# Twelve attention and feed-forward layers on one core: ternary weights made inside the cross-attention stage ahead, rows and context read in place, and small biases computed on GpSimd

### Which function is being tuned?

```python
x = _layernorm(x + _L0_xattn_ref(x, ctx_2048, ...))   # q int8 per head, 16 heads of 16, softmax over 64 context rows
x = _layernorm(x + _L1_ffn_ref(x, ...))
x = _layernorm(x + _L2_attn_ref(x, ...))
x = _layernorm(x + _L2_xattn_ref(x, ctx_2048, ...))   # linear cross attention with a sigmoid gate
x = _layernorm(x + _L2_ffn_ref(x, ...))               # ternary weights, int8 rows, biases
x = _layernorm(x + _L3_attn_ref(x, ...))
x = _layernorm(x + _L3_xattn_ref(x, ctx_2048, mask))  # one head, masked softmax over 64 context rows
x = _layernorm(x + _L3_ffn_ref(x, ...))               # ternary weights, int8 rows, Hadamard transform of the hidden rows

def bit_linear(x, w, b):            # of _L2_ffn_ref; L3 is alike, without b
    scale_x = 127.0 / clip(max(abs(x)), 1e-5)
    x_dq = clip(round(x * scale_x), -128, 127) / scale_x
    gamma_w = clip(mean(abs(w)), 1e-5)
    w_dq = clip(round(w / gamma_w), -1, 1) * gamma_w
    return einsum(x_dq, w_dq) + b
gate = silu(bit_linear(x, gate_w, gate_b)); val = bit_linear(x, val_w, val_b)
return bit_linear(gate * val, out_w, out_b)
```

### What does the change do?

It has six parts.

1. In L0X the two biases of a slot are no longer made by two DVE instructions but by two POOL instructions (`pool_bias`), a product and an addition, for both heads at once. DVE's slot has the maximum alone, ACT waits for POOL (`bias_ready`), and DVE waits for the bias of slot p-4 before it writes a maximum's buffer again. The longer side steps are cut in pieces that stand in successive slots: `vec_side_rest` in two, the rows' scaling in two, `pool_q` in five (slots 8 to 12 of 16). The power -1/2 moves from slot 13 to slot 15.
2. In L2X and L3X POOL copies nothing. PE turns the rows straight from `X` (`pe_turn_rows`) and reads the context where it lies. L3X loses its first block and the clearing behind it; the mask's four instructions stand at the head of DVE's list.
3. The weights of L2F and L3F are made by a class of its own, `TernaryWeights`, whose pieces stand at the ends of slots 1 to 9 of L2X and slots 3 to 9 of L3X. The instructions are those of before. L1F makes its weights at its own start as before.
4. In L2F the gates of tile t stand in slot t+2, not t+1 (`GL` is 2), and what follows them one slot later; the norm's scaling moves from DVE to ACT, with a small POOL instruction (`shift`) that makes its bias.
5. ACT's table for silu is loaded at the end of L2X and L3X, not within L2F and L3F.
6. Each of the three ternary stages has one more block that clears semaphores.

The diff, cut to its core:

```diff
+    def pe_turn_rows(self, pe, bank=0, t=0):
+        c = self.core
+        if t:
+            pe.wait_ge(self.xT_ready, t)
+        xt = c.bank(bank).rearrange("p (k t) -> p k t", k=KC)
+        for k in range(KC):
+            for j in range(TT):
+                last = pe.transpose(xt[:, k, j * P:(j + 1) * P], c.X[:, (t + 1) * TT + j, k * P:(k + 1) * P], c.k["ident"])
         last.then_inc(self.xT_made, 1)
 
...
+        def pool_bias(p, t):
+
+            g = p.eng
+            b, j, m = t // PAIRS, t % PAIRS // (PAIRS // TT), t % (PAIRS // TT)
+            at = j * HEADS + 2 * m
+            g.wait_ge(max_ready, t + 1)
+            p(g.tensor_tensor(nmq[:, t % 4, :], nmx[:, t % 4, :], qs[:, b % 2, at:at + 2], ALU.mult))
+            if t >= 4:
+                g.wait_ge(exp_ready, t - 3)
+            p(g.tensor_scalar(nms[:, t % 4, :], nmq[:, t % 4, :], LN255, None, ALU.add), bias_ready, free=True)
 
...
                     b, j, m = place(p)
-                    a.wait_ge(max_ready, p + 1)
+                    a.wait_ge(bias_ready, p + 1)
                     if p >= 4:
...
@@ -907,13 +944,11 @@
                 v = Counted(eng, S.vec_step)
 
                 def maxima(p):
-                    b, j, m = place(p)
+                    if p >= 4:
+                        eng.wait_ge(bias_ready, p - 3)
                     eng.wait_ge(scores_made, p + 1)
-                    v(eng.tensor_reduce(nmx[:, p % 4, :], c.ps[:, 2 * (p % 3):2 * (p % 3) + 2, :], AX.X, ALU.max, negate=True))
-                    for x in range(2):
-                        at = j * HEADS + 2 * m + x
-                        v(eng.tensor_scalar(nms[:, p % 4, x:x + 1], nmx[:, p % 4, x:x + 1], qs[:, b % 2, at:at + 1], LN255,
-                                            ALU.mult, ALU.add), max_ready if x else None, free=True)
+                    v(eng.tensor_reduce(nmx[:, p % 4, :], c.ps[:, 2 * (p % 3):2 * (p % 3) + 2, :], AX.X, ALU.max, negate=True),
+                      max_ready, free=True)
 
                 def outputs(b):
...
-                    if i >= 0 and s % PAIRS == VALUE_LAG:
+                    if 0 <= i < SEQS and s % PAIRS == VALUE_LAG:
                         outputs(i)
-                    if i >= 0 and s % PAIRS == 15:
-                        S.vec_norm_scale(v, i + 1, i)
+                    if s % PAIRS < 2 and i >= 1:
+                        vec_scale_row(v, i - 1, s % PAIRS)
 
             @block.gpsimd
             def _(g):
...
+        if self.norms:
+            self.ln_ready, = self.sem("ln_ready")
+        if self.biases:
+            self.rem = self.piece = None
+            self.piece_ready, self.rem_ready, self.brow_ready = self.sem("piece_ready", "rem_ready", "brow_ready")
+            if scratch is not None:
+                self.rem = scratch[:, 0:2 * F1024].rearrange("p (u f) -> p u f", u=2)
+                self.piece = scratch[:, 2 * F1024:3 * F1024].bitcast(BF16).rearrange("p (u f) -> p u f", u=2)
+
+    def pe_sums(self, pe, bank=0):
+        pe.wait_ge(self.sums_ready, 1)
+        pe.wait_ge(self.last_sums_ready, 2)
+        self.total = self.core.bank(bank)[:, 0:3]
+        pe.matmul(self.total, self.core.ones[:], self.tot[:, 0:3], start=True, stop=True).then_inc(self.sums_made, 1)
+
+    def act_sum(self, a, m):
+        if m == 2:
+            a.wait_ge(self.loaded, 16)
+        else:
+            a.wait_ge(self.last_sums_ready, 1)
+        a.activation(self.junk, self.parts[m], ACT.Abs, accum_out=self.tot[:, m:m + 1]).then_inc(self.last_sums_ready, 1)
...
+    def vec_round(self, v, m, step):
+
+        e, part = v.eng, self.parts[m]
+        out = flat(self.Wb[m][:, 0:KC] if m < 2 else self.Wb[m][:])
+        if self.norms:
+            if step == 2:
+                e.wait_ge(self.part_ready, m + 1)
+                v(e.tensor_scalar(out, part, MAGIC, MAGIC, ALU.add, ALU.subtract), self.w_ready, free=True)
+        elif m == 2:
+            if step == 2:
+                e.wait_ge(self.part_ready, 3)
+                v(e.tensor_scalar(out, out, -1.0, 1.0, ALU.max, ALU.min), self.w_ready, free=True)
+        elif step == 0:
+            if m == 0:
+                v(e.tensor_scalar(part, part, self.inv[:, 0:1], MAGIC, ALU.mult, ALU.add))
+        elif step == 1:
+            if m == 1:
+                e.wait_ge(self.part_ready, 1)
+            v(e.tensor_scalar(part, part, MAGIC, 1.0, ALU.subtract, ALU.min))
+        else:
+            v(e.tensor_scalar(out, part, -1.0, None, ALU.max), self.w_ready, free=True)
+
+
+def sublayer_ternary_ffn(core, n, prefetch, kind, T=None):
 
 
...
+    GL = 2 if biases else 1
+    LAG = 4 + GL
     HB = 3 if kind == "L2F" else 2
...
+                def norm(t):
+                    a.wait_ge(shift_ready, t + 1)
+                    a.activation(row(t), c.R[:, t % 2, :], ACT.Identity, bias=shift[:, t % 2:t % 2 + 1],
+                                 scale=c.rs[:, t % 2:t % 2 + 1]).then_inc(rows_done, 1)
...
-                    prepare(0)
-                else:
-                    a.activation(warm[:], c.ones[:, 0:1], ACT.Silu)
-                for s in range(NT + 4):
-                    if 1 <= s <= NT:
-                        silu(s - 1, 0)
...
-                    if s == 0:
-                        prepare(1)
-                    if 3 <= s < NT + 3:
-                        round_hidden(s - 3)
+                    if biases and s > LAG:
+                        norm(s - LAG - 1)
+                    if made_here and s == 0:
+                        T.act_magic(a, 1)
+                    if GL + 2 <= s < NT + GL + 2:
+                        round_hidden(s - GL - 2)
                     if hadamard and 2 <= s < NT + 2:
                         for x in range(2):
...
@@ -1741,7 +1855,12 @@
                         k = (s - LAG) % 2
                         g.wait_ge(S.var_ready, s - LAG + 1)
                         g.tensor_tensor(c.rs[:, k:k + 1], c.ve[:, k:k + 1], c.mhalf[:, 0:1], ALU.pow).then_inc(S.rstd_ready, 1)
+                        if biases:
+                            g.wait_ge(S.rstd_ready, s - LAG + 1)
+                            g.tensor_scalar(shift[:, k:k + 1], c.mv[:, k, 0:1], c.rs[:, k:k + 1], -1.0, ALU.mult,
+                                            ALU.mult).then_inc(shift_ready, 1)
         S.clear()
+        T.clear()
...
@@ -3016,7 +3135,7 @@
                             pe.wait_ge(S.y_read, t)
                         S.pe_project_on(pe, w["wo"], 6, t)
                     if s < NS:
-                        S.pe_turn_x(pe, t=s)
+                        S.pe_turn_rows(pe, t=s)
 
             @block.scalar
             def _(a):
@@ -3031,6 +3150,15 @@
                         a.activation(gt[:, t % 2], gt[:, t % 2], ACT.Tanh, scale=0.5).then_inc(g_ready, 1)
                     if s < NS:
                         S.act_xT(a, t=s)
+                    if s in (1, 2):
+                        T.act_sum(a, 3 - s)
+                    if 3 <= s < 6:
+                        T.act_bias_rows(a, s - 3)
+                    if s in (6, 7):
+                        T.act_magic(a, s - 5)
+                    if s == 8:
+                        T.act_round_last(a)
+                T.act_warm(a)
 
             @block.vector
...
+                    if s == 1:
+                        T.vec_sum(v)
+                    if s == 3:
+                        T.vec_scales(v)
+                        T.vec_round(v, 0, 0)
+                    if s in (4, 5):
+                        T.vec_bias_rest(v, s - 4)
+                    if s in (6, 7):
+                        T.vec_round(v, 0, s - 5)
+                    if s == 8:
+                        T.vec_round(v, 1, 1)
+                        T.vec_round(v, 1, 2)
+                    if s == 9:
+                        T.vec_round(v, 2, 2)
 
             @block.gpsimd
             def _(g):
-                for s in range(NS + 3):
-                    if s < NS:
-                        if s:
-                            g.wait_ge(S.xT_made, s)
-                        g.tensor_copy(c.Xc[:], c.X[:, bass.ds((s + 1) * TT, TT), :]).then_inc(S.x_copied, 1)
-                        if s >= 2:
-                            g.wait_ge(o_made, s - 1)
-                        g.tensor_copy(KV[:, s % 2].rearrange("p f d -> p (f d)"),
-                                      KVall[:, s].rearrange("p f d -> p (f d)")).then_inc(kv_copied, 1)
-                    if s >= 3:
-                        S.pool_rstd(g, s - 3)
+                for t in range(NS):
+                    S.pool_rstd(g, t)
         S.clear()
...
+def cross_and_ternary(cross, kind, scratch=False):
+
+
+    def run(core, n, prefetch, prefetch_next):
+        at = width(BLOBS[n][1])
+        with TernaryWeights(core, n + 1, kind, core.region[n % 2][:, at:] if scratch else None) as T:
+            cross(core, n, prefetch, T)
+            sublayer_ternary_ffn(core, n + 1, prefetch_next, kind, T)
+    return run
...
```

(4 more changed lines are left out.)

389 lines of the change are left out of this document (218 added, 171 removed).

### Where does the old version spend its time?

How to read it: one execution, slowest core, us unless ns; L and a number is a source line. 1 busy time by engine, 2 the same in 40 slices (tenths; PEclk the granted TensorE clock), 3 DMA queues, 4 the chain that set the end, 5 groups by cost and what they waited for, 6 DMA issues and landing times. The chain is left out here.

```text
span 3466.3 us, 55449 instructions
## 1 busy us (share of the span) xinstructions
PE 2951.1 (85%) x17052; PEld 2165.6 (62%) x17052; DVE 2517.0 (73%) x7963; ACT 1902.3 (55%) x5765; POOL 540.8 (16%) x736
## 2 busy tenths in 40 slices
PE   8986774969999999874599866699999999999566
PEld 5763443847777777551267642377777777778354
DVE  4667886468888887668856477677767767676598
ACT  4656885236565555447522245466666666666343
POOL 0003120111111110221112113211111111111100
PEclk9996556989999999886589988799999999999587
DMA  1005775000000000101100121000000000000012
GB/s 65 2 1 101 130 124 156 1 16 1 1 1 1 1 1 1 46 10 46 31 17 1 51 119 37 25 1 1 1 1 1 1 1 1 1 1 1 37 28 46
DMA packets 192547, 96.26 MB, mean 28 GB/s; under 512 B 186240, under 2 KB 190464, under 8 KB 190592
## 3 DMA queue, kind: packets, MB, share of 16 engines
q1 hardware_dynamic: 192256, 92.73, 11.2%
HBM read 44.47 MB, written 2.10 MB: 13 GB/s over the span
## 5 line engine op out<-in xcount | busy, mean ns | idle before, releaser
L337 PE MATMUL ps<-s_weights_b,s_XT 128*128 128x512 f32 (+1 forms) x640 | 298.4, 596 | 12.4 <-ACT L1A_qn L2260 5.6
L2402 ACT ACTIVATE L3A_probs<-L3A_masked,L3A_negmax 128x128 f32<-128x128 f32 (+1 forms) x512 | 233.1, 467 | 90.5 <-DVE L3A_negmax L2453 90.5
L2325 POOL TENSOR_TENSOR L3A_rstd<-L3A_ve,s_mhalf 128x4 f32<-128x4 f32 x144 | 145.1, 1008 | 822.4 <-DVE L3A_ve L2285 822.4
L2372 PE MATMUL ps<-s_weights_b,L3A_OT 128*128 128x256 f32 x1024 | 263.1, 380 | 0.0
L2453 DVE CUSTOM_DVE_ANT_0 L3A_masked<-ps,L3A_hidden,L3A_negrstd 128x128 f32<-128x128 f32 (+1 forms) x512 | 192.7, 414 | 86.2 <-PE ps L2344 75.2
L337 PE MATMUL ps<-s_weights_b,s_Xc 128*128 128x512 f32 x512 | 240.9, 593 | 0.0
L2250 ACT ACTIVATE s_oT<-ps 128x128 bf16<-128x128 f32 x576 | 151.2, 277 | 141.3 <-PE ps L337 140.5
L2309 DVE TENSOR_TENSOR L3A_rot<-ps,L3A_G 128x512 f32<-128x512 f32 x144 | 99.6, 692 | 177.0 <-ACT s_oT L2250 130.5
L881 ACT ACTIVATE L0X_pf<-ps,L0X_bias,L0X_qscale 128x512 int16<-128x512 f32 x256 | 196.0, 786 | 42.1 <-DVE L0X_bias L915 41.5
L2372 PEld LDWEIGHTS ps<-s_weights_b,L3A_OT 128*128 128x128 f32 x1024 | 175.2, 191 | 13.2
L337 PEld LDWEIGHTS ps<-s_weights_b,s_XT 128*128 128x128 f32 x640 | 121.9, 209 | 94.4 <-issue 73.3
(11 more groups left out here) (539 smaller groups left out, 8277.8 us busy)
## 6 DMA issues: line engine op xcount, KB each, us to landing
s_weights_b<-w_L3A SPq DMA_DIRECT2D x1, 9984.0 KB, 26.8
s_weights_b<-w_L1A SPq DMA_DIRECT2D x1, 7936.0 KB, 21.5
s_weights_a<-w_L2F SPq DMA_DIRECT2D x1, 4226.0 KB, 13.2
s_weights_b<-w_L1F SPq DMA_DIRECT2D x1, 3840.0 KB, 11.9
s_weights_b<-w_L3F SPq DMA_DIRECT2D x1, 3136.0 KB, 10.0
s_weights_a<-w_L2A SPq DMA_DIRECT2D x1, 2898.0 KB, 9.9
s_weights_a<-w_L0F SPq DMA_DIRECT2D x1, 2176.0 KB, 8.1
L0X_pT<-L0X_pf SPq DMA_TRANSPOSE x128, 3.2
```

Source lines behind the costliest of these rows:

```text
L337: last = pe.matmul(out, lhs(k), rhs(k), start=(k == 0), stop=(k == n - 1))
L2325: p.tensor_tensor(rstd[:, j, 4 * slot(g):4 * slot(g) + 4], src[:, j, :], c.mhalf[:, 0:4], ALU.pow).then_inc(pow_ready, 1)
L2372: last = pe.matmul(c.bank(3)[:, j * DM:(j + 1) * DM], OT[:, u % 4, j * P:(j + 1) * P], w["wo"][:, h, :], start=(h == 0 and j == 0), stop=( ...
L2402: last = a.activation(pr[:, u % 4, cols], ms[:, u % 2, cols], ACT.Exp, bias=nmx[:, h, j:j + 1], scale=-1.0, accum_out=sm[:, h, j:j + 1])
```

### How long did it take before?

| | us |
|---|---|
| median of 3 runs (3464.50 to 3470.30) | 3465.81 |
| the profiled execution, its own time | 3468.8 |
| its span, first to last instruction | 3466.3 |
| L0X, from its weights' successor load to the next stage's | 263.71 to 573.10 |
| L2X | 1954.04 to 2051.89 |
| L2F | 2051.89 to 2197.37 |
| L3X | 3209.77 to about 3275.6 |
| L3F | from about 3275.6 on |

### What was expected?

No engine was full over the span, so each stage had its own limit. Terms -9 + 1.5 + 11 - 20 - 4 - 10 = -30.5 took 3468.8 to 3438.3, forecast 3435 us as a median; range 3412 to 3458.

### Faster or slower?

The changed kernel takes 3420.76 us (median of 4 runs, 3418.61 to 3422.30), against 3465.15 of the kernel before on the same chips (4 runs); the ratio is .9869, with a 95% interval of .9852 to .9886. That is 44.4 us less, where 30.8 were forecast. The profiled execution took 3418.6, span 3416.5.

The account below looks back on a forecast made before the run.

Parts of the forecast that it names:

- L0X, -9: L0X: ACT's stalls at quantizing and statistics shrink, plain slots gain nothing; -1.1 us for each of 8 sequences.
- it can only cost where ACT has run out of work: L0X: the bias path over POOL, some .27 us longer, costs only at ACT's stalls, not in every slot.
- L2X, +11: L2X: weights' pieces lengthen DVE's slots, less .25 us slack each; start gains .75; bounds +7 to +15.
- moved, not hidden: Rival, L2X: PE idles behind the pieces, the clock falls, L2X pays some 9 us more; 3444, chance .13.
- L2F, -20: L2F: first hidden rows 13.6 us earlier, tile intervals 6.7 less, tail .3 more; bounds -14 and -27.
- charging the same .65 for the clock's dips: L2F: mean tile interval taken as about 5.6 us plus .65, 6.3 x 15 = 95 against 101.67.
- L3X, -4: L3X: start -3.8 us, steady slots of 5.85 give -8, DVE's added work +8; bounds -1 and -9.
- my forecast with its own bounds: Whole kernel: forecast 3435 us, own range 3424 to 3446, chance .53.
- The two middle rivals: L2X's clock falls behind the pieces (3444, chance .13); L2F keeps its intervals, +6.7 us (3442, chance .12).
- All of DVE's time back: Rival, L0X: DVE's .26 us a slot comes back whole, -33 not -9; 3411, chance .15.
- slower: Rival, L0X: the hop over POOL is paid in each of 128 slots, +35 us not -9; 3479, chance .07.
- my price for it, 3.0 and 1.4: L3X and L2X: POOL's power held up beside DVE's pieces; without that, 3.0 and 1.4 us cheaper, whole 3431.

Follow-up runs that it names:

- the kernel with the weights elsewhere: Changed kernel with the weights of L2F and L3F made at the start of their own stages, rows still read in place: 3431.9 us, ratio .9911.
- GL = 1: Changed kernel with the gates of L2F in slot t+1 again, the norm's scaling still on ACT: 3435.6 us, ratio .9921.
- the longer hop: Changed kernel with a second small POOL product, used by nobody, in the path of each L0X bias: 3431.0 us, ratio .9901.

### Why was the prediction right, and where its sizes were off?

**L0X, -9: measured -8.6.** The working held in its main parts. One stall that PE causes grew by .28 (forecast .27), the gain is where the side steps were (1.36 to .38, and the 1.03 gone), and DVE's time did not come back (-33 was the rival); ACT, busy 168 of 192 us, has little left to give. That the stage came within .4 of the sum is in part luck: a steady sequence gained 1.55, not 1.1, and the stage's start lost 1.4 that the sum didn't have. .27 more of a hop costs as much as if a seventh of the slots paid it. What I priced low is POOL's q work; its five pieces were charged .1 to .3, which is right for pieces, but in one block it costs 27 us. The move to POOL alone, without that split, would have made the kernel 20 us slower in this stage. The step "it can only cost where ACT has run out of work" holds for a hop of .5 us; a queue of 5.5 makes ACT run out of work itself, for 4.52.

**L2X, +11: measured +5.7**, in an execution with the short form; six of eight executions of this code have the long one, 105.8, which would be +7.9. The kernel before has a single trace, so which of its lengths 97.8 is stays open. The pieces cost 9.8, against 11.0 in my sum; the term mis-sized is the slack of a slot, .25 where it is .5. POOL's copy had made DVE's scalings longer, so its end gives .27 a slot to DVE, which I didn't count. What the rival "moved, not hidden" needed, a clock that falls behind the pieces, did not come: it is 1.00 from 1990 to 2020 us. The rest, 97.8 to 93.8 for reading in place, was put at 0 in my sum (-.75 and +.75). Of these 4.0 the copy's load on DVE is nothing (93.8 with it). By DVE's products with the gate, 2.0 lie ahead of the first one (32.2 us after the start before, 30.1 in the kernel with the weights elsewhere), 1.7 in one slot that took 9.38 and not 7.69, and .3 behind the last. Both places go with the clock, which stood at .57 and .79 in two stretches of 8 us of the stage's first 40 before, and in one such stretch, at .79, in the kernel with weights elsewhere (the first 8 us apart, .82 and .81). That the change itself brings this about isn't shown: no run gives PE its wait for the two copies back, which my sum put at .75, and the changed code has both lengths.

**L2F, -20: measured -27.3.** First hidden rows: -13.0, forecast -13.6. The tile at full clock: 5.60, forecast 5.5 to 5.6. The mis-sized term is "charging the same .65 for the clock's dips": the rows gave .60 (6.78 less 6.18), and after the change the mean is .26 above the full-clock tile. With the chain cut, PE has a tile of work ahead, and the dips are fewer: PEclk .97 between 2100 and 2150 us, against .90 between 2099 and 2172 before. From 2088 us to the last two tiles none shows, the tiles standing 5.54 to 5.67 apart. Intervals -13.7 in place of -6.7, nearly all of the miss. (The bound of 5.8 a tile was summed to -27; its terms give -28.) `GL = 1` gives 14.5 back, and shows the same .78 over the stage as before: gates a slot later are worth more than half of L2F's gain. The weights' move is worth 17.0 in this stage; the two sum to 31.5 and not to 27.3, so they don't simply add up, as far as a trace of L2F tells that (3.5). The tail got .5 shorter, not .3 longer.

**L3X, -4: measured -4.0**, of -10.9 and +6.8, where I had -11.8 and +8. The slot without pieces is 5.78 (5.85 forecast); the pieces were 1.2 cheaper. **L3F, -10: -10.4.** **Clearing blocks, +1.5:** between ACT's last row and the next stage's load L2F's end has 1.25 us, against 1.14 between DVE's last and the load before; at this one border a block costs about .1, not .5.

**The chances.** The branch that I gave .53, my forecast with its own bounds, did not quite come: 3420.8 lies below its 3424, by L2F's intervals. The two middle rivals were wrong in direction: L2F's intervals did shorten, and the weights' work was not merely moved (16.6 paid for 28.4). "All of DVE's time back" and "slower" fall by L0X's 300.8 and by the longer hop's 5.1. POOL was held up beside DVE, 1.74 and 2.48 against .69, but my price for it, 3.0 and 1.4, was wrong as the price of a place: taking it away made the stages longer.

### What carries over to other kernels?

When a short step moves to another engine, price the hop by the stalls that it can lengthen, not by all slots, but then look at the longest block that stands in that engine's queue: here .27 more of a hop cost 5 us, an uncut block 27. When a chain through one slot is cut, the clock's dips can be paid less too (.26 a tile for .60 here), so a mean pitch must not be carried over with its old surcharge. Work moved into an engine's idle time should be priced against the idle time that will be there after the change, with whatever slowed that engine taken out. Before a pass goes to an engine with idle time, look at what stands behind it in that engine's list: 2.1 us ahead of one copy on ACT cost a slot 3.3.

### What was not expected of the hardware?

A DVE pair of scalings over 128x256 takes .86 alone and 1.13 beside a POOL copy of 128x512; a pair of bias pieces of 2.63 takes 2.87. A POOL power of 128x2 takes .69, also beside such a pair, and 1.74 or 2.48 when DVE runs one or two passes over 128x2048 beside it. A POOL bias made by one instruction of 128x1 with its scale in a tile takes .27, against .20 and .22 for a product and an addition of 128x2. Stages with the same code differ between executions by 2 to 4 us (L2X 103.6 or 105.8, L2F 114.7 to 118.2, L0A 250.8 to 254.8, L3A 1009.2 to 1012.7), while L0X repeats within .4 and L3X within .1. In L2X and L0A the traces show the granted clock at its lower level for a while more or less; for L3A that isn't shown. A difference of 2 us in one stage is told by its slots, not by its length.
